# Graph attention with a softmax by sorted blocks on one core: gathers held to four in flight, the factor exp(0.01 r) moved to the gathered rows, unread matmuls added

**Trace summary.** The page is one execution under the profiler, slowest core; times in us unless marked ns, Lnnn a source line. Parts: engine busy times, 40 slices in busy tenths (PEclk is TensorE's granted clock), DMA queues, the critical chain, the costliest instruction groups (busy, mean ns, idle before and its releaser), DMA issues.

```text
span 333.8 us, 4174 instructions
## 1 busy us (share of the span) xinstructions
PE 268.6 (80%) x1245; PEld 133.1 (40%) x1245; DVE 198.8 (60%) x332; ACT 214.9 (64%) x261; POOL 90.1 (27%) x92
## 2 busy tenths in 40 slices
PE   4792546964969999999997989999998503999991
PEld 2591335321424444445443444444443201444440
DVE  0779899999867967888756473554555400031333
ACT  2496268797599899998989978897998200020101
POOL 5501477788878500000000000740000071000000
PEclk9955558999797999999999999999999755999997
DMA  5002599736566500000000000000000054001111
GB/s 156 0 2 58 154 349 407 251 131 189 165 211 189 166 2 0 1 2 0 0 0 2 0 0 2 32 31 2 0 0 1 10 164 141 0 0 33 31 31 31
DMA packets 13905, 24.60 MB, mean 74 GB/s; under 512 B 1728, under 2 KB 8256, under 8 KB 13888
## 3 DMA queue, kind: packets, MB, share of 16 engines
q0 software_dynamic: 5632, 18.88, 16.9%
q1 hardware_dynamic: 8256, 5.50, 5.6%
HBM read 21.23 MB, written 3.15 MB: 73 GB/s over the span
## 4 chain that ended last, share of the span: by engine, by line
PE 53%; ACT 12%; DVE 11%; issue 5%; POOL 5%; DMA 3%; ACTq 1%; POOLq 0%; DVEq 0%
PE ps L423 20%; PE ps L470 13%; PE ps L438 11%; POOL A L277 3%; DVE stage L870 3%; ACT stage L590 2%; ACT stage L588 2%; DMA A<-adjT,perm 2%; DVE A L196 2%; ACT A L518 2%; PE ps L417 2%; ACT stage L597 2%; POOL d_b L296 2%; PE ps L427 2%; PE ps L389 2%
## 5 line engine op out<-in xcount | busy, mean ns | idle before, releaser
L423 PE MATMUL ps<-A,D 128*128 x372 | 88.0, 387 | 0.5
L438 PE MATMUL ps<-stage,xws 128*128 128x512 f32 x128 | 61.9, 607 | 3.5 <-DVE stage L876 3.5
L870 DVE TENSOR_TENSOR stage<-tmp,stage 128x1024 f32<-128x1024 f32 x32 | 39.3, 1227 | 37.8 <-ACT stage L590 37.7
L296 POOL DMA_INDIRECT d_b<-crow,ranku x16 | 18.1, 1132 | 145.2 <-DVE crow L886 95.8
L470 PE MATMUL ps<-A,D 128*128 128x512 f16 x192 | 44.1, 391 | 14.7 <-DMA D<-d_b 14.7
L876 DVE SCALAR_TENSOR_TENSOR stage<-ps,stage 128x1024 f32<-128x1024 f32 x32 | 39.2, 1224 | 24.4 <-ACT stage L597 23.6
L423 PEld LDWEIGHTS ps<-A,D 128*128 x372 | 36.7, 99 | 40.9 <-issue 9.8
L597 ACT ACTIVATE stage<-stage,ebias 128x1024 f32<-128x1024 f32 x32 | 36.7, 1148 | 12.5 <-DVE stage L870 12.5
L277 POOL DMA_INDIRECT A<-adjT,perm x31 | 38.0, 1226 | 18.3 <-issue 8.5
L588 ACT ACTIVATE stage<-ps 128x1024 f32<-128x1024 f32 x32 | 32.5, 1016 | 9.2 <-PE ps L427 8.7
L590 ACT ACTIVATE stage<-stage,epst 128x1024 f32<-128x1024 f32 x32 | 36.7, 1148 | 1.0
(11 more groups left out here) (167 smaller groups left out, 274.2 us busy)
## 6 DMA issues: line engine op xcount, KB each, us to landing
tmp<-xT SPq DMA_DIRECT2D x4, 256.0 KB, 4.2
d_xw<-stage SPq DMA_DIRECT2D x1, 1024.0 KB, 5.1
D<-d_b SPq DMA_DIRECT2D x4, 256.0 KB, 3.6
out<-crow SPq DMA_DIRECT2D x4, 256.0 KB, 2.3
A<-adjT,perm POOLq DMA_INDIRECT x31, 5.4
xws<-d_xw,perm POOLq DMA_INDIRECT x16, 3.5
d_b<-crow,ranku POOLq DMA_INDIRECT x16, 2.2
stage<-wT SPq DMA_DIRECT2D x1, 64.0 KB, 1.8
```

The lines of the kernel that those rows point to most:

```text
L423: nc.tensor.matmul(num[bank + c], D[:, d, bass.ds(slot, 1), :], A[:, h, bass.ds(k, 1), a, c * W:(c + 1) * W], start=False, stop=False, ski ...
L438: nc.tensor.matmul(bt[2 * h + c], xws[:, J * FEAT:(J + 1) * FEAT], L_t[t % LRING][:, c * W:(c + 1) * W], start=(J == 0), stop=(J == NB - 1 ...
L870: V.tensor_tensor(L, lz[t % 2], L, ALU.subtract).then_inc(S["sub_done"], 1)
```

**Timings so far.**

| | before |
|---|---|
| median of 3 runs | 336.99 us (336.2 to 361.44) |
| profiled execution | 335.54 us, span 333.8 us |
| PE busy | 268.6 us (80%) |
| VectorE (DVE) busy | 198.8 us (60%) |
| ScalarE (ACT) busy | 214.9 us (64%) |
| GpSimd (POOL) busy | 90.1 us (27%) |
| chain that ended last | PE 53%, ACT 12%, DVE 11%, issue 5%, POOL 5%, DMA 3% |

**Task.**

```python
XW = X @ W
s_col = XW @ a[0, :f]                       # c
s_row = XW @ a[0, f:]                       # r
Z1  = leaky_relu(s_row[:, None] + s_col[None, :], negative_slope=0.01)
den = exp(Z1)
num = A @ den
att = where(num != 0, den / where(num != 0, num, 1.0), 0.0)
out = layernorm(X + A @ (att @ XW))
```

**Modification.** The new constants are FLIGHT = 4 and OWN_CASTS = 2. Cut to its core:

```diff
-    cols = [np.where(b == 0, 1.0, SLOPE), ...]
+    cols = [np.where(b == 0, 1.0 - SLOPE, 0.0), ...]
 ...
         def low_part(engine, n):
-            return engine.tensor_tensor(A[:, h, b, 1, :], raw[n], A[:, h, b, 0, :], ALU.subtract)
+            return engine.scalar_tensor_tensor(A[:, h, b, 1, :], raw[n], ecol[:, b:b + 1], A[:, h, b, 0, :], ALU.mult, ALU.subtract)
 # GpSimd
+            for g in range(3):
+                o = 32 * g + NB
+                nc.gpsimd.memset(Ef[:, o:o + (R + 1) * (NB - 1) + 1:R + 1], 1.0).then_inc(S["e_zero"], 1)
 ...
             for n in range(NB):
+                if n >= FLIGHT:
+                    pool.wait_ge(S[f"g{n - FLIGHT}"], 16)
                 fetch(n)
 # TensorE
+            def keep_warm(count, bank):
+                for _ in range(count):
+                    nc.tensor.matmul(ps[:, bank, :], sums[:, 0:P], sums[:, 0:W], start=True, stop=True)
+            pe.wait_ge(S["warm_sb"], 1)
+            keep_warm(4, 5)
             pe.wait_ge(S["in_w"], 32)
             nc.tensor.matmul(bt[0][:, 0:2], wTs[:, :], a2s[:, :], ...).then_inc(S["p_wa"], 1)
+            keep_warm(5, 5)
 ...
             nc.tensor.matmul(bt[0][:, 0:NB], onesr[0:1, :], rs[0:1, :], ...).then_inc(S["thr"], 1)
+            nc.tensor.transpose(num[0][0:NB, 0:P], rs[:, :], ident[:, :]).then_inc(S["p_rst"], 1)
 ...
+            keep_warm(10, 2)
             place_sorted(1)
+            keep_warm(4, 2)
 ...
             mm.then_inc(S["crow_t"], 1)
-            pe.wait_ge(S["e_hi"], 6)
+            pe.wait_ge(S["slot_hot"], 1)
+            pe.wait_ge(S["rst_sb"], 1)
+            nc.tensor.matmul(num[1][:, 0:NS], rst, slot_hot, start=True, stop=True).then_inc(S["p_slot"], 1)
+            pe.wait_ge(S["e_hi"], 3)
 # ScalarE
+            nc.scalar.mul(rst, num[0][0:NB, 0:P], 1.0 - SLOPE).then_inc(S["rst_sb"], 1)
-            (8 exponentials of r and 0.01 r into eexp and E)
+            (4 of 0.99 r into eexp and E; one of 0.01 r into ecol)
 ...
             def high_part(n):
-                nc.scalar.copy(A[:, 0, n, 0, :], raw[n]).then_inc(S["hi_done"], 1)
+                nc.scalar.activation(A[:, 0, n, 0, :], raw[n], ACT.Copy, scale=ecol[:, n:n + 1]).then_inc(S["hi_done"], 1)
             nc.scalar.copy(crow[:, :], ...).then_inc(S["crow_sb"], 1)       # behind high_part 0 to 9
-            high_part(CROW + 1)
 ... # den_logs: the slots' r + c
-                    nc.scalar.activation(z[:, o:o + P], crow[:, bass.ds(jc[s], P)], ACT.Identity, bias=rslot[:, s:s + 1])
+                    nc.scalar.activation(z[:, o:o + P], crow[:, bass.ds(jc[s], P)], ACT.Relu, bias=rslot[:, s:s + 1], scale=1.0 - SLOPE)
 ...
             den_logs(0)
-            for n in range(CROW + 2, NB - 2):
+            for n in (CROW + 1, CROW + 2):
                 high_part(n)
             den_logs(1)
-            for n in range(NB - 2, NB):
+            for n in range(CROW + 3, NB - OWN_CASTS):
                 high_part(n)
+            den_exps(0)
+            den_exps(1)
             weights(0)
-            den_exps(0)
-            den_exps(1)
-            den_logs(2)
             for c in range(2):
                 split_sums(c)
+            den_logs(2)
             den_exps(2)
 ... # in the loop
-                if t in (NB - 4, NB - 3):
-                    nc.scalar.activation(e01[...], rrow[...], ACT.Exp, bias=sc[:, 1:2], scale=SLOPE)
 ... # behind the loop
+            nc.scalar.copy(BT[:, 3 * W:N], bt[3]).then_inc(S["bt3_sb"], 1)
 # VectorE
+            V.memset(sums[:, 0:W], 0.0).then_inc(S["warm_sb"], 1)
 ... # staircase_slots, its end
-                link(V.tensor_tensor(s3, steps[:, 1, :]..., ramp..., ALU.is_equal))
-                link(V.tensor_tensor(s3, s3, rs..., ALU.mult))
-                V.tensor_reduce(rslot[:, :], s3, AX.X, ALU.add).then_inc(S["slots_ready"], 1)
+                V.tensor_scalar(slot_hot, steps[0:NB, 1, :], cstt[0:NB, 1:2], None, ALU.is_equal).then_inc(S["slot_hot"], 1)
+            def slot_values():
+                dve.wait_ge(S["p_slot"], 1)
+                V.tensor_copy(rslot[:, :], num[1][:, 0:NS]).then_inc(S["slots_ready"], 1)
-            def leaky_relu(i):
-                V.scalar_tensor_tensor(z, z, SLOPE, z, ALU.mult, ALU.max).then_inc(S["d_lz"], 1)
 ...
-            for n in range(8):
+            residual(0)
+            residual(1)
+            slot_values()
+            for n in range(2, NB - OWN_CASTS):
                 residual(n)
-            leaky_relu(0)
-            (residuals 8 to 15, leaky_relu(1), den_halves(0), weights_low(0), den_halves(1), leaky_relu(2))
+            den_halves(0)
+            for n in range(NB - OWN_CASTS, NB):
+                high_part(n)                        # now a multiply by ecol
+                residual(n)
+            den_halves(1)
+            weights_low(0)
 ... # in the loop and behind it: BT is copied where it was multiplied by e01
```

More of the change, by code:

```diff
@@ L22 @@
 CROW = 9
+FLIGHT = 4
+OWN_CASTS = 2
 AHEAD = 3
@@ L37, in constants @@
     b = (q % 32) // NB
-    cols = [np.where(b == 0, 1.0, SLOPE), np.where(b == 0, q % NB, -(q % NB)), 1.0 - b, -1.0 * b]
+    cols = [np.where(b == 0, 1.0 - SLOPE, 0.0), np.where(b == 0, q % NB, -(q % NB)), 1.0 - b, -1.0 * b]
     rows = np.concatenate([np.arange(NB) + NB - 1.0, np.arange(NS) * 1.0, np.arange(NB) * P + P - 1.0, np.arange(NB) * P])
@@ L91, in graph_attention_layernorm @@
         c99 = sb("c99", [P, NB])
-        ebias = sb("ebias", [P, NB])
+        ecol = sb("ecol", [P, NB])
         zlate = sb("zlate", [P, W])
@@ L115, in graph_attention_layernorm @@
         grp = sortw[:, 2 * NB:3 * NB]
-        eexp = sortw[:, 3 * NB:5 * NB].rearrange("p (i b) -> p i b", i=2)
+        eexp = sortw[:, 3 * NB:4 * NB]
         rank = sortw[:, 5 * NB:7 * NB].rearrange("p (i b) -> p i b", i=2)
@@ L139, in graph_attention_layernorm @@
         left = xws[:, 968:968 + NB]
+        rst = xws[0:NB, 512:512 + P]
+        slot_hot = xws[0:NB, 480:480 + NS]
         rowtop = xws[0:1, 384:384 + P]
@@ L153, in graph_attention_layernorm @@
         raw = raw_late + raw_late[1:] + [spare[:, :]]
-        e01 = crow
         lz = [tmp[:, 0:H], tmp[:, H:N]]
@@ L177, in graph_attention_layernorm @@
         bt = [ps[:, NC + c, :] for c in range(NC)]
-        names = """in_w in_x0 in_x1 in_x2 in_x3 in_ws in_c p_wa wa_sb p_row p_col r_even r_odd rcol_sb ccol_sb p_xw xw_sb xw_out
+        names = """warm_sb p_rst rst_sb slot_hot p_slot in_w in_x0 in_x1 in_x2 in_x3 in_ws in_c p_wa wa_sb p_row p_col r_even r_odd rcol_sb ccol_sb p_xw xw_sb xw_out
             const ramp flags flags_used flags_sum own vals_r vals_c pv where hots p_place perm_r perm_c rs_ready cs_ready thr hot p_pre top p_top rowtop cmax crow_t crow_sb
             slots_ready mask_ready hi_done hi_dve lo_dve e_zero e_hi e_ready p_sums sums_hi sums_sb
-            m_ready e_exp v d_z d_lz d_exp d_lo e01_ready bias_ready w_exp w_hi w_lo num_ready
-            lz_ready sq_done ln_done sub_done exp_done att_ready bt_added bt_sb b_t b_sb bt0_sb b_t0 b0_sb b_out
+            m_ready e_exp v d_z d_exp d_lo bias_ready w_exp w_hi w_lo num_ready
+            lz_ready sq_done ln_done sub_done exp_done att_ready bt_added bt_sb bt3_sb b_t b_sb bt0_sb b_t0 b0_sb b_out
             b_lo b_in0 b_in1 b_in2 b_in3 ht ht_sb h_t x_in var std y_ready stored""".split()
@@ L236, in _ @@
             nc.gpsimd.memset(E[:, :, :], 0.0).then_inc(S["e_zero"], 1)
+            pool.wait_ge(S["e_zero"], 1)
+            Ef = E[:, :, :].rearrange("p b r -> p (b r)")
+            for g in range(3):
+                o = 32 * g + NB
+                nc.gpsimd.memset(Ef[:, o:o + (R + 1) * (NB - 1) + 1:R + 1], 1.0).then_inc(S["e_zero"], 1)
             pool.wait_ge(S["const"], 3)
@@ L460, in _ @@
             for c in (2, 3):
-                pe.wait_ge(S["bt_sb"], c - 1)
+                pe.wait_ge(S["bt_sb" if c == 2 else "bt3_sb"], 1)
                 transpose_b(c, c - 2).then_inc(S["b_t"], 1)
@@ L492, in _ @@
                                ).then_inc(S["xw_sb"], 1)
+            act.wait_ge(S["p_rst"], 1)
+            nc.scalar.mul(rst, num[0][0:NB, 0:P], 1.0 - SLOPE).then_inc(S["rst_sb"], 1)
             act.wait_ge(S["m_ready"], 1)
-            nc.scalar.activation(eexp[:, 0, :], rs[:, :], ACT.Exp, bias=sc[:, 0:1]).then_inc(S["e_exp"], 1)
-            nc.scalar.activation(eexp[:, 1, :], rs[:, :], ACT.Exp, bias=sc[:, 1:2], scale=SLOPE).then_inc(S["e_exp"], 1)
-            act.wait_ge(S["e_zero"], 1)
+            nc.scalar.activation(eexp, rs[:, :], ACT.Exp, bias=sc[:, 0:1], scale=1.0 - SLOPE).then_inc(S["e_exp"], 1)
+            nc.scalar.activation(ecol[:, :], rs[:, :], ACT.Exp, bias=sc[:, 1:2], scale=SLOPE).then_inc(S["e_exp"], 1)
+            act.wait_ge(S["e_zero"], 4)
             Ef = E[:, :, :].rearrange("p b r -> p (b r)")
             for g in range(3):
[L499 to L502, removed]
+                o = 32 * g
```

(82 more changed lines are left out.)

**Forecast.** TensorE was taken to bound the row loop, so the change could pay only ahead of it: 3 us kept of 4.4, plus perhaps 0.5 in the loop and its end, 336.99 - 3.5 = 333.5 us, range 328.5 to 338.

**Effect.** Change in run time: +0.33%.

| | before | after |
|---|---|---|
| median of 34 runs each | 336.94 us | 337.89 us |
| ratio of the times, 95% interval | 1 | 1.0033 (1.0016 to 1.0049) |
| profiled execution, its span | 335.54 us, 333.8 us | 339.96 us, 338.2 us |
| VectorE busy | 198.8 us | 195.9 us |
| ScalarE busy | 214.9 us | 212.3 us |

The kernel is 0.3% slower where 1% less was forecast.

What follows compares the result with a forecast made beforehand.

Steps and rivals of the forecast that it cites:

- priced at up to 1 us, for the tenth gather: Ahead of the loop: four gathers in flight may push the tenth gather back by up to 1 us.
- strongest way to the other side: Idle DMA engines, twelve held gathers each 0.7 us later: casts end 8 us later, loop starts 5 us later, 342 us.
- I keep 3 us of the 4.4: Ahead of the loop: 4.4 us of VectorE and start-up time saved, of which 3 us was counted as gain.
- The terms of VectorE: Ahead of the loop: slots' r 1.6 us less, leaky step 3.0 us less, two casts 1.4 us more.
- The start of the rows of r: Ahead of the loop: unread matmuls in front let TensorE start at full pace, saving about 1.2 us of 5.26.
- The 0.5 us of the loop and its end: Exponentials of 0.01 r removed inside the loop and the copy split at its end: perhaps 0.5 us saved.
- That TensorE bounds the loop: Row loop, 100 to 169.7 us: TensorE busy 69.24 of 69.70 us, its matmuls unchanged, so gains come only ahead.

**Why the prediction was wrong.**

The forecast was 333.5 us, 3.5 us less; the kernel took 337.89 us, a ratio of 1.0033 (1.0016 to 1.0049). The main cause is the hold of the gathers to four in flight: it moved the last issues of the first half in among VectorE's residuals (the float16 low parts), and one of them took 11.75 us there instead of about 1 us. With the hold alone taken away the ratio was 0.9948 (0.9920 to 0.9977), 2.9 us less. With the third batch's slot rows (r + c for the staircase) also put back ahead of the copy of the sums on ScalarE it was 0.9901 (0.9876 to 0.9927), which is the gain forecast.

- **The hold was priced at up to 1 us, for the tenth gather, and this step failed.** In the old kernel that price about holds: the hold alone gave 1.0030 (0.9997 to 1.0063). In the changed one the hold moved gather 12's issue from 52.5 us, ahead of VectorE's residuals, to 56.8 us, among them, and there the issue took 11.75 us. ScalarE's casts of gathers 12 and 13 waited to 71.81 and 74.40 us, and the chain that ended last goes through that issue. The prediction's strongest way to the other side named late gathers and a late loop, by a uniform 0.7 us a gather with idle DMA engines between; the lateness came from one single issue.
- **The long issue is made by what VectorE does ahead of the residuals, not by their form.** It was there when the residual had the factor, a constant in its place, and the old subtraction (11.75, 11.18 and 11.15 us), and never in the old kernel. With two waits that let VectorE run empty, behind the slots' one-hot compare and behind the copy of the slots' r, it was gone (no issue over 1.72 us ahead of the loop), hold and all. So the way in over the new compare and copy belongs to the cost. Which of the two waits did it, and whether the old reduction in that place would do the same, was not tried.
- **What the long issue alone costs is not settled.** With the two waits the ratio was 0.9993 (0.9959 to 1.0027), which overlaps that of the change; with the constant for the factor the long issue was there and the ratio was 0.9993 as well. It ended only where VectorE next had to wait, so its cost goes by when that is. The traces put 6.3 us of front (from the first gather's issue to the loop) on the hold, the medians 2.9 us of time; those are two single executions, so the medians decide.
- **"I keep 3 us of the 4.4", the work taken off VectorE and the start, failed also without the hold.** The terms of VectorE were real: residuals began 2.4 us earlier, counted from the first gather. But up to 74.9 us the chain that ended last ran, in the kernel before, over the gathers and ScalarE (casts, c's row, the slots' rows and exponentials) and not over that work, and without the hold ScalarE copied c's row 19.39 us behind the first gather's issue, 19.23 us before. Two prices were not in the sum: the residual with a factor starts every 1.19 us instead of 1.13, some 1.1 us on the 19 ahead of the loop (an estimate, 19 x 0.06 us), and a cast with the factor takes ScalarE 1.15 us instead of 1.04. VectorE then waited for ScalarE, whose third batch came behind the sums: 1.74 us idle. Without the hold the front took 52.79 us against 52.01 before, no gain at all; that trace is 1.5 us shorter than that of before by the start (0.45 us) and the stretch behind the front (1.8 us, mostly the group of matmuls told below). With the third batch put forward the idle time fell to 0.43 us and the ratio by 0.0047, the two intervals overlapping a little.
- **The start of the rows of r was right in kind.** The eight passes took 4.06 us instead of 5.26, and the first gather was issued at 36.35 us instead of 37.15: 0.8 us of the 1.2. Over all traces the passes took 3.67 to 4.60 us in the eight with the unread matmuls and 5.26 and 6.74 us in the two without, so one pair of traces does not size this term. The slow start is read from the weight loads alone, 0.34 and then 0.19 us; the granted clock is 1.00 from 5 to 11 us in both traces.
- **The 0.5 us of the loop and its end is not shown.** From the loop's first subtraction to the end the traces have 242.8 us after and 244.6 before, but the difference is mostly one group of four matmuls at the loop's end, 2.00 us against 3.52, which ran at a granted clock of 1.00 and 0.55 of full speed (2.4 GHz, and close to the lower level of 1.2 GHz); with the two waits the same stretch took 244.3 us again.
- That TensorE bounds the loop, and that nothing there would change, was right: 44.86 of 45.00 us busy in the stretch from 130 to 175 us.

**What to carry to other kernels.**

A limit on transfers in flight is priced by where it moves the last issues, not by the mean delay: look at what the engines beside the issuer do at the new time. Where GpSimd issues DMAs beside a dense run of VectorE, look at its longest issue; a wait of VectorE on its own work ahead of the run is cheap to try (here it took the long issue away, and 0.004 of the time, not clear of noise). Count work as saved only where it lies on the chain that ended last. And when work leaves one engine, look for the engine that it will wait for next, with the order of that engine's queue as the change leaves it.

**What the runs showed of the hardware.**

One GpSimd DMA issue, 0.94 us when alone, took 11.15 to 11.75 us beside a run of VectorE operations of 1.20 to 1.27 us each. In four of the six traces that have it, it ended 0.8 us behind the end of that run, and in two inside it, 0.7 us behind the end of the cast that VectorE's next residual waits for: GpSimd seems to get in where VectorE has to wait. A shorter case stands ahead of it: the issue at 53.16 us in the changed kernel took 3.31 us and ended 0.8 us behind the two residuals that come before the copy of the slots' r. The DMA engines moved 13 GB/s from 60 to 70 us in that trace, 193 GB/s in that of the kernel before. The same run of operations, entered behind a wait of VectorE on its own work, let each issue pass in about 1 us. The length of the operations seems to tell the two states apart: in the trace without the hold and without the factor the old subtraction lasted 1.206 us in the dense run and 1.226 us behind an idle stretch; in the kernel before, whose run was entered from a reduction, it lasted 1.220 us and issues passed in 1.0 to 2.0 us.

The Trainium skill, "SBUF — State Buffer", section "Who interferes with whom", says that VectorE's copies, casts and TENSOR_SCALARs can take a port pair shared with GpSimd, that a VectorE instruction with two SBUF inputs, as the residual is, contends with a GpSimd instruction that reads SBUF, and that the other engine then blocks fully for the whole instruction. That agrees with a full block; but here the block lasted over nine instructions, 11.75 us, none of which took over 1.3 us. That the pair stays taken through operations that follow without a break would fit the runs; no run here looked at the ports, so it stays a conjecture.
